# Graph network, two layers: a new order inside the attention stage, early loads, and a shared home for gathered rows

## The chip, the cores and the metric

The kernel runs on one core of one Trainium2 chip. Its time is device microseconds of one execution, from a median of several runs. The core has TensorE (PE: matmuls and transposes, its weight loads shown as PEld), VectorE (DVE), ScalarE (ACT), GpSimd (POOL, which also issues the indirect DMAs) and SyncE (SP, which issues the plain loads and stores). Each engine works through its own instructions in program order; semaphores couple them.

## What is computed

There are 100000 nodes with 256 features and 25000 edges sorted by target. Cut to what matters:

```python
# layer 0
h_fwd, h_rev = x @ W_forward.T, x @ W_reverse.T
messages = h_fwd[src] * direction[:, 0:1] + h_rev[src] * direction[:, 1:2]
scores   = leaky_relu(einsum('ef,hf->eh', messages, attn))          # 4 heads
e        = exp(scores - scores.max(axis=0))
out0     = [segment_sum(messages * e[:, h] / segment_sum(e)[dst]) for h in heads]
x = layernorm(x + out0)
# layer 1
ee = edge_attr_64 @ W_edge.T;  m = x @ W_n2m.T
q, k, v = (m @ W.T + b for W, b in (q, k, v));  e = ee @ We.T
alpha = segment_softmax(sum(q[dst] * (k[src] + e)) * scale)
out   = segment_sum((v[src] + e) * alpha)
x_r   = m @ Wskip.T + bskip
beta  = sigmoid(concat(out, x_r, out - x_r) @ Wbeta.T)
x = layernorm(x + (beta * x_r + (1 - beta) * out) @ W_m2n.T)
```

Only nodes that are the target of an edge need the attention; all others need a dense path of their own.

## The kernel before, in words

It has four stages, each a block of its own with a barrier of all engines at its end.

The **setup** prepares folded weights, index tables and mask rows.

The **node stage** (lines 498 to 926) runs over 196 groups of 512 nodes and writes every node's output as if it had no edges. Beside that, once for every four groups, it gathers a chunk of source rows (49 chunks of 512 edges), turns them into messages, stores the gathered rows in `src_rows`, and scatters each target's position into the table `place`. When its loop is over, POOL issues the first `EARLY` = 8 calls of `find` (lines 455 to 467 hold `gather`, `scatter`, `find`): each is one indirect DMA that looks 128 source nodes up in `place`. There are 196 of them in the kernel; `AHEAD` = EARLY + 49 + 8 = 65 are done before the attention stage.

The **segment stage** (lines 928 to 1085) runs over the 49 chunks: ACT weights messages with their exponentials, PE turns them, DVE scans them along the edges with a mask (segment sums), PE turns them back, DVE divides and adds the target's own row, and SP stores the sum to `touched`. POOL gathers those own rows (`fetch`, four indirect DMAs a chunk) into `s_rows`, which it first sets to zero, and issues one `find` a chunk and eight at the end. After its loop SP issues the first loads of the attention stage: source rows, edge attributes and mask rows of four chunks, then, when all stores have landed, the target rows of four chunks.

The **attention stage** (lines 1092 to 1568) goes over the chunks in the opposite direction. A chunk passes through it in steps: `pipeline(engine, 49, (fn, lag), ...)` has, in step s, each listed function called for chunk s - lag, in the order in which they are listed, and this list is the engine's program order. POOL's list is unrolled: `move` (four gathers of touched rows), the first half of `write` (two scatters of output rows), `rstds` (one power operation, for which DVE's variances must be there), the second half of `write`, `find_rest` (the remaining finds, 2.6 a chunk in the mean). What the change concerns are the lists of PE (line 1320), ACT (line 1412) and DVE (line 1566): on PE `source` turns the normalised source rows, `scores` sums q times k over a head, `outputs` makes the output rows from `a_mix_T`; on DVE `score` forms q times k (`a_product_T`), `mix_difference` and `mix_both` form `a_mix_T`; on ACT `gate_exp` is the first of three functions for beta. The waits are in each function's `sem_wait` lines.

## Time and profile before

| | us |
|---|---|
| median of three runs | 2423.95 (2421.99 to 2426.95) |
| the profiled execution | 2432.11 |
| its span, first to last instruction | 2429.4 |
| busy: PE, DVE | 2117.4 (87%), 2152.4 (89%) |
| busy: ACT, POOL | 1796.4 (74%), 1925.2 (79%) |
| granted TensorE clock, mean | 0.920 of full |

The profile page gives busy times over the whole span, the span in 40 slices, the chain of work that ended last, the costliest groups of instructions and the DMA issues. A busy share over the whole span mixes four stages that have different limits, so the views by stretch of time say more: the stage table, the timeline around each barrier, and waits and groups within the attention stage. "Idle before <- X" is the time in which an engine had nothing to do just ahead of an instruction, and what it waited for.

### The profile page before, as it was taken

Reading aid. Unit: us, or ns where it says so; the run is one execution under the profiler, and the core shown is the slowest. Engines: PE = TensorE matmul, PEld = TensorE weight load, DVE = VectorE, ACT = ScalarE, POOL = GpSimd, SP = SyncE. Lnnn points to the kernel's source line nnn. Section 1 sums busy time; section 2 is a strip of 40 time slices with the busy share of each in tenths; the row PEclk is TensorE's granted clock in tenths of the full one; section 3 lists DMA queues with packets and bytes.
Section 4 is the critical chain, followed back from the end, with each engine's and each line's share of the span. In section 5 each row is a group of like instructions: output and inputs, shape, how many; then the busy total and the mean of one; then the engine's idle time right before and its main releaser. Section 6 shows DMA issues by size and latency. Waiting matters only on the chain.

```text
span 2429.4 us, 45412 instructions
## 1 busy us (share of the span) xinstructions
PE 2117.4 (87%) x9364; PEld 1406.9 (58%) x9364; DVE 2152.4 (89%) x6432; ACT 1796.4 (74%) x5199; POOL 1925.2 (79%) x1852
## 2 busy tenths in 40 slices
PE   2999999999999999994888782799999999999995
PEld 1677777777777777673565551455555555555553
DVE  3899999999999999994999994788898988989883
ACT  0899998999999999996555551477777777777774
POOL 1889989889998988997777775778877777777754
PEclk9999999999999999997655755799999999999997
DMA  1677777777777777763555554233333333333311
GB/s 62 191 250 246 241 236 247 250 242 250 237 243 246 249 244 246 238 238 117 160 166 166 167 167 161 92 117 108 119 114 105 128 104 129 104 125 108 104 41 38
DMA packets 185952, 412.81 MB, mean 170 GB/s; under 512 B 67077, under 2 KB 90648, under 8 KB 185884
## 3 DMA queue, kind: packets, MB, share of 16 engines
q1 hardware_dynamic: 135060, 335.15, 40.8%
q0 software_dynamic: 50176, 76.79, 11.6%
q8 instruction: 20, 0.33, 0.1%
q14 instruction: 48, 0.39, 0.1%
q10 hardware_dynamic: 648, 0.15, 0.0%
HBM read 258.09 MB, written 180.12 MB: 180 GB/s over the span
## 4 chain that ended last, share of the span: by engine, by line
DVE 24%; PE 16%; issue 7%; POOL 3%; DVEq 1%; ACT 1%; SPq 0%; DMA 0%; POOLq 0%; ACTq 0%
DVE s_running L1020 5%; DVE a_stats L1482 4%; PE banks L1315 4%; PE banks L1071 4%; DVE a_running_weight L1530 2%; DVE s_running_exp L1022 2%; DVE a_target_T L1459 2%; DVE a_top L1442 2%; PE banks L1317 2%; PE banks L1073 2%; PE banks L1262 2%; PE banks L1248 2%; DVE a_mix_T L1543 1%; POOL chunk_rows L457 1%; DVE a_beta_difference L1537 1%
## 5 line engine op out<-in xcount | busy, mean ns | idle before, releaser
L890 ACT ACTIVATE node_squares<-node_x 128x256 bf16<-128x256 f32 x784 | 317.5, 407 | 84.4 <-DVE node_x L646 84.1
L810 PE MATMUL banks<-w_out,node_xrT 128*128 128x257 f32 x1568 | 371.8, 380 | 0.1
L810 PEld LDWEIGHTS banks<-w_out,node_xrT 128*128 128x128 f32 x1568 | 297.8, 190 | 125.0 <-issue 93.6
L646 DVE SCALAR_TENSOR_TENSOR node_x<-banks,node_beta,chunk_rows 128x256 f32<-128x256 f32 x784 | 338.8, 477 | 11.1 <-ACT node_beta L875 7.3
L731 POOL TENSOR_TENSOR node_rstd<-node_var,node_power 128x8 f32<-128x8 f32 x196 | 329.6, 1682 | 18.0 <-DVE m_index L664 5.3
L1055 ACT ACTIVATE s_weighted<-msgs,s_exp 128x64 f32 (+1 forms) x784 | 192.4, 333 | 146.3 <-DVE s_exp L1009 146.3
L609 DVE BATCH_NORM_STATS2 node_stats<-chunk_rows 128x6 f32<-128x256 f32 x784 | 273.4, 410 | 6.9 <-DMA chunk_rows<-in_x 6.9
L457 POOL DMA_INDIRECT places_found<-place,srcr_i x196 | 231.5, 1181 | 58.9 <-issue 57.7
L461 POOL DMA_INDIRECT out<-a_out,first_i x196 | 211.8, 1081 | 64.7 <-issue 53.3
L794 PE MATMUL banks<-ident,chunk_rows 128*128 128x128 f32 x1568 | 214.8, 280 | 55.1 <-DVE chunk_rows L633 55.0
L457 POOL DMA_INDIRECT m_rows<-in_x,m_index x196 | 212.2, 1083 | 50.5 <-issue 24.7
L457 POOL DMA_INDIRECT chunk_rows<-touched,places_found x196 | 199.5, 1018 | 65.0 <-issue 58.2
L457 POOL DMA_INDIRECT s_rows<-in_x,last_i x196 | 202.9, 1035 | 60.1 <-issue 59.2
L461 POOL DMA_INDIRECT place<-m_value,m_place_index x196 | 206.2, 1052 | 47.6 <-issue 25.0
L633 DVE TENSOR_SCALAR chunk_rows<-chunk_rows,node_mean_var,node_rstd 128x256 f32<-128x256 f32 x588 | 238.3, 457 | 0.0
L794 PEld LDWEIGHTS banks<-ident,chunk_rows 128*128 128x128 f32 x1568 | 170.6, 142 | 89.5 <-DVE chunk_rows L633 83.2
L802 PE MATMUL banks<-node_xT,w_qx 128*128 128x512 f32 x392 | 201.7, 596 | 0.0
L863 ACT ACTIVATE node_xT<-banks 128x1024 f32<-128x1024 f32 x196 | 197.3, 1007 | 5.3 <-PE banks L794 5.3
L803 PE MATMUL banks<-node_xT,w_qx 128*128 128x512 f32 x392 | 201.1, 594 | 0.0
L750 POOL TENSOR_SCALAR node_out<-node_x,node_rstd 128x256 f32<-128x256 f32 x392 | 199.4, 516 | 0.6
L904 ACT ACTIVATE node_out<-node_x,node_rstd 128x256 f32<-128x256 f32 x392 | 177.1, 505 | 2.8 <-POOL node_rstd L741 2.8
L1315 PE MATMUL banks<-w_out,a_mix_T 128*128 128x256 f32 x392 | 124.6, 400 | 59.2 <-DVE a_mix_T L1543 55.6
(226 smaller groups left out, 5294.1 us busy)
## 6 DMA issues: line engine op xcount, KB each, us to landing
chunk_rows<-in_x SPq DMA_DIRECT2D x196, 512.0 KB
out<-node_out SPq DMA_DIRECT2D x195, 512.0 KB, 2.7
src_rows<-m_rows SPq DMA_DIRECT2D x49, 512.0 KB, 4.2
touched<-s_total SPq DMA_DIRECT2D x49, 512.0 KB, 3.0
chunk_rows<-src_rows SPq DMA_DIRECT2D x49, 512.0 KB, 3.5
chunk_rows<-touched SPq DMA_DIRECT2D x49, 512.0 KB, 4.6
s_mask<-mask_rows SPq DMA_DIRECT2D x49, 128.0 KB, 4.4
a_mask<-mask_rows SPq DMA_DIRECT2D x49, 128.0 KB
```

Of the source, the lines that this page charges most:

```text
L457: nc.gpsimd.indirect_dma_start(o, None, table, bass.IndirectOffsetOnAxis(index, 0), bounds_check=bound, oob_is_err=False).then_inc(s, 16)
L461: nc.gpsimd.indirect_dma_start(table, bass.IndirectOffsetOnAxis(index, 0), i, None, bounds_check=bound, oob_is_err=False).then_inc(s, 16)
L609: last = v.bn_stats(st[:, slot % 2, j, :], xin[:, slot, j, :])
L633: last = v.tensor_scalar(x1[:, slot, j, :], xin[:, slot, j, :], mv[:, slot % 2, j, 0:1], rstd[:, slot % 2, j:j + 1], ALU.subtract, ALU.mult)
L646: last = v.scalar_tensor_tensor(x2[:, slot, j, :], banks[:, 4 + j, 0:D], beta[:, slot, j:j + 1], x1[:, slot, j, :], ALU.mult, ALU.add)
L731: g.tensor_tensor(rstd[:, h, :], var[:, h, :], power[:], ALU.pow).then_inc(rstd_ready, 1)
L794: last = t.transpose(banks[:, k, j * P:(j + 1) * P], x1[:, slot, j, k * P:(k + 1) * P], ident[:])
L802: t.matmul(banks[:, 2, :], w_qx[:, 0, M:2 * M], xT[:, slot % 2, 0, :], start=True, stop=False)
L803: t.matmul(banks[:, 2, :], w_qx[:, 1, M:2 * M], xT[:, slot % 2, 1, :], start=False, stop=True).then_inc(xrp_ready, 1)
L810: last = t.matmul(banks[:, 4 + j, 0:D + 1], xrT[:, slot % 2, j * P:(j + 1) * P], w_out[:], start=True, stop=True)
L890: a.activation(sq[:, slot, j, :], x2[:, slot, j, :], ACT.Square, accum_out=ssq[:, slot, j:j + 1]).then_inc(ssq_ready, 1)
L1315: t.matmul(y, mix[:, cols], w_out[:, 0:D], start=True, stop=False)
```

## The change

In all three loops below a list's order is the program order of that engine, and a lag one lower with a place at the end of the list means the same sequence of chunks, only ahead of `outputs` and not behind it.

- PE: `source` and `scores` come at the end of a step, just ahead of `outputs`; before, they opened the following step, behind it.
- DVE: `score` comes ahead of `mix_difference` and `mix_both`; before, it was the last of its step.
- ACT: `gate_exp` comes ahead of `parts_over` and `exps`.
- `find`: none at the end of the node stage, one a chunk and five (before: eight) behind the segment loop, the rest (142, before 131) in the attention stage, 2.8 a chunk (before 2.6).
- The gathered rows of the segment stage lie in the half of `chunk_rows` that the node stage used; their zeroing is gone. `edge` is set in the setup and not in the segment stage.
- SP issues source, edge and mask loads of chunks 0 to 3 within the segment loop, at its chunks 4 to 7; behind the loop only the target rows of chunk 0 are left; those of chunks 1 to 3 are issued at the beginning of the attention stage.

```diff
-        EARLY = 8
-        AHEAD = EARLY + CH + 8
+        AHEAD = CH + 5
...
                 g.memset(fill[:], int(NONE)).then_inc(fill_set, 1)
+                g.memset(edge[:], 0.0).then_inc(edge_set, 1)
+                pool.wait_ge(edge_set, 1)
+                g.memset(edge[:, :, :, R:R + 1], 1.0).then_inc(edge_set, 1)
...
                 pool.wait_ge(placed, 16 * G * CH)
-                for k in range(EARLY):
-                    find(k, last_node)
...
-            rows = SS("s_rows", [P, U, G, D])
+            rows = chunk_rows_sb[:, 1]
...
-                g.memset(rows[:], 0.0).then_inc(zeroed, 1)
-                g.memset(edge[:], 0.0).then_inc(edge_set, 1)
-                pool.wait_ge(edge_set, 1)
-                g.memset(edge[:, :, :, R:R + 1], 1.0).then_inc(edge_set, 1)
...
                 def find_first(c, slot, turn):
-                    find(EARLY + c, last_node)
+                    find(c, last_node)
                 unrolled(CH, (fetch, 0), (find_first, 0))
-                for k in range(EARLY + CH, AHEAD):
+                for k in range(CH, AHEAD):
...
                     sp.dma_start(mask[:, slot, :], m.partition_broadcast(P)).then_inc(s_mask_in[slot], 16)
+                    if isinstance(c, int) and U <= c < 2 * U:
+                        load_source(sp, c - U, slot)
+                        load_edge(sp, c - U, slot)
+                        load_mask_rows(sp, c - U, slot)
...
                 pipeline(sp, CH, (load_mask, 0), (keep, 4))
-                for c in range(U):
-                    load_source(sp, c, c)
-                sp.wait_ge(edge_set, 2)
-                for c in range(U):
-                    load_edge(sp, c, c)
-                    load_mask_rows(sp, c, c)
                 for s in range(U):
                     sp.wait_ge(stored[s], 16 * len(range(s, CH, U)))
-                for c in range(U):
-                    load_target(sp, c, c)
+                load_target(sp, 0, 0)
...
                 def load_rows(c, slot, turn):
                     if isinstance(c, int) and c < U:
+                        if c > 0:
+                            load_target(sp, c, slot)
                         return
...
-                    reach = lambda c: min(AHEAD + 13 * c // 5 + min(c, 7), T)
+                    reach = lambda c: min(AHEAD + 14 * c // 5 + min(c, 8), T)
...
-                pipeline(pe, CH, (source, 2), (scores, 4), (gates, 5), (target, 2), (values, 4), (queries, 3), (keys, 3),
-                         (skips, 3), (edges, 1), (outputs, 5))
+                pipeline(pe, CH, (gates, 5), (target, 2), (values, 4), (queries, 3), (keys, 3),
+                         (skips, 3), (edges, 1), (source, 1), (scores, 3), (outputs, 5))
...
-                pipeline(act, CH, (take_skips, 4), (take_source, 2), (take_edges, 2), (squares, 6), (parts_over, 4), (exps, 4),
-                         (gate_exp, 5), (gate_log, 5), (gate_beta, 5), (take_queries, 3), (final, 6), (normalise_source, 1),
+                pipeline(act, CH, (take_skips, 4), (take_source, 2), (take_edges, 2), (squares, 6), (gate_exp, 5), (parts_over, 4), (exps, 4),
+                         (gate_log, 5), (gate_beta, 5), (take_queries, 3), (final, 6), (normalise_source, 1),
                          (den_log, 4), (reciprocals, 4))
...
-                         (scan, 4), (scan_weight, 4), (mix_difference, 5), (mix_both, 5), (messages, 4),
-                         (differences, 4), (score, 3))
+                         (scan, 4), (scan_weight, 4), (score, 3), (mix_difference, 5), (mix_both, 5), (messages, 4),
+                         (differences, 4))
```

## Rows read from the trace of the kernel before

**Rows 1.** Stage table: stretch, its length, busy PE, PEld, DVE, ACT, POOL, clock, DMA, GB/s
```profile
1126.00:1143.00 17.00, 0.00 (x0) 0.00 (x0) 0.21 (x2) 1.23 (x2) 8.18 (x8) 0.50 0.12 38
1143.00:1482.00 339.00, 268.98 (x1176) 189.06 (x1176) 314.45 (x391) 192.41 (x784) 261.99 (x254) 0.59 0.54 160
1482.00:1509.00 27.00, 1.08 (x4) 0.72 (x4) 0.32 (x2) 1.28 (x1) 7.98 (x13) 0.50 0.69 236
1600.00:2323.00 723.00, 671.06 (x2544) 376.37 (x2543) 650.10 (x1560) 534.37 (x1151) 575.75 (x475) 1.00 0.35 114
2323.00:2430.00 107.00, 76.40 (x261) 42.40 (x259) 60.20 (x116) 61.83 (x148) 48.30 (x42) 0.88 0.11 38
```

**Rows 2.** Timeline, POOL, from node to segment stage: start, duration, idle before
```profile
1126.14 1.17 POOL L457 DMA_INDIRECT places_found<-place,srcr_i  x1 [0.17 <-issue]
...
1135.45 1.00 POOL L457 DMA_INDIRECT places_found<-place,srcr_i  x1 [0.30 <-issue]
1143.14 3.51 POOL L959 MEMSET s_rows<- 128x4096 f32 x1 [6.69 <-POOLq L135]
```

**Rows 3.** Timeline, SP: the last node store, and the loads behind the segment loop
```profile
1126.00 0.31 SPq L588 DMA_DIRECT2D out<-node_out  x1
...
1481.90 2.27 SPq L478 DMA_DIRECT2D chunk_rows<-src_rows  x4
...
1493.69 3.71 SPq L482 DMA_DIRECT2D chunk_rows<-touched  x4
```

**Rows 4.** The page's DMA issues: count, size, median us from issue to landing
```profile
out<-node_out SPq DMA_DIRECT2D x195, 512.0 KB, 2.7
...
touched<-s_total SPq DMA_DIRECT2D x49, 512.0 KB, 3.0
...
chunk_rows<-touched SPq DMA_DIRECT2D x49, 512.0 KB, 4.6
```

**Rows 5.** Timeline, last DVE sum of the segment stage, first POOL gather of the attention stage
```profile
1480.28 1.22 DVE L1041 TENSOR_TENSOR s_total<-s_ratio,s_rows 128x1024 f32<-128x1024 f32 x1
...
1502.10 1.01 POOL L457 DMA_INDIRECT chunk_rows<-touched,places_found  x1 [3.50 <-DMA chunk_rows<-touched]
```

**Rows 6.** DVE's first operation of each attention step, 1600 to 2323: durations, first and last start
```profile
L1441 DVE COPY a_top<-a_top x42: 153/154/155, 1599.9 to 2322.4; 128x1 f32<-128x1 f32 x42
```

**Rows 7.** Waits 1600 to 2323, DVE and then PE: total us, times, longest
```profile
DVE a_top L1441 <- PE banks L1262: 37.4, 42, 1.4
DVE a_message_T L1551 <- ACT a_reciprocal L1401: 23.9, 41, 0.9
...
PE banks L1315 <- DVE a_mix_T L1543: 47.4, 41, 1.7
PE banks L1294 <- ACT a_exp_z L1369: 3.5, 6, 0.8
```

**Rows 8.** Groups, POOL, 1600 to 2323: busy us, mean ns; idle before and its releasers
```profile
L461 POOL DMA_INDIRECT out<-a_out,first_i x164 | 176.3, 1075 | 45.5 <-issue 45.5
L457 POOL DMA_INDIRECT chunk_rows<-touched,places_found x164 | 166.9, 1018 | 52.0 <-issue 49.7 <-DMA places_found<-place,srcr_i 2.3
L457 POOL DMA_INDIRECT places_found<-place,srcr_i x106 | 138.9, 1310 | 32.4 <-issue 31.1 <-ACT a_normal L1409 1.2
L1214 POOL TENSOR_TENSOR a_rstd<-a_var,a_power 128x12 f32<-128x12 f32 x41 | 94.7, 2310 | 17.5 <-DVE a_var L1508 17.2
```

**Rows 9.** Timeline, POOL, the power operations of three steps that follow each other
```profile
1799.25 2.30 POOL L1214 TENSOR_TENSOR a_rstd<-a_var,a_power 128x12 f32<-128x12 f32 x1 [1.03 <-DVE a_var L1508]
...
1817.19 2.33 POOL L1214 TENSOR_TENSOR a_rstd<-a_var,a_power 128x12 f32<-128x12 f32 x1
...
1834.89 2.30 POOL L1214 TENSOR_TENSOR a_rstd<-a_var,a_power 128x12 f32<-128x12 f32 x1 [0.35 <-DVE a_var L1508]
```

**Rows 10.** Timeline, last steps of the attention stage: a PE operation, a DVE operation
```profile
2377.19 1.10 PE L1294 MATMUL banks<-a_target_T,w_qx 128*128 128x512 f32 x2 [0.71 <-ACT a_exp_z L1369]
...
2386.95 0.15 DVE L1441 COPY a_top<-a_top 128x1 f32<-128x1 f32 x1 [2.29 <-PE banks L1262]
```

More of the change, by code:

```diff
@@ L214, in gnn_kernel @@
             pe_step, dve_step, pool_step, ld = (sem(n) for n in ("setup_pe", "setup_dve", "setup_pool", "setup_loads"))
-            pads, fill_set = sem("pads_set"), sem("fill_set")
+            pads, fill_set, edge_set = sem("pads_set"), sem("fill_set"), sem("edge_set")
             n_loads = [0]
@@ L947, in gnn_kernel @@
             fetched, s_mask_in, stored = sems("s_rows_in"), sems("s_mask_in"), sems("s_stored")
-            edge_set = sm("s_edge_set")
-            (exps_ready, zeroed, weighted, turned_in, scanned, back_ready, den_ready, rec_ready, ratio_ready,
-             total_ready) = (sm("s_" + n) for n in ("exps", "zeroed", "weighted", "turned", "scanned", "back",
+            (exps_ready, weighted, turned_in, scanned, back_ready, den_ready, rec_ready, ratio_ready,
+             total_ready) = (sm("s_" + n) for n in ("exps", "weighted", "turned", "scanned", "back",
              "den", "rec", "ratio", "total"))
@@ L958, in _ @@
                 last_node = g.to_reg(N - 1)
-                g.memset(rows[:], 0.0).then_inc(zeroed, 1)
-                g.memset(edge[:], 0.0).then_inc(edge_set, 1)
-                pool.wait_ge(edge_set, 1)
-                g.memset(edge[:, :, :, R:R + 1], 1.0).then_inc(edge_set, 1)
                 def fetch(c, slot, turn):
                     sem_wait(pool, total_ready, c, back=U)
-                    if c == 0:
-                        pool.wait_ge(zeroed, 1)
                     pool.sem_inc(issued, 1)
```

## The prediction

> **What bounds the kernel now.** I read the stage table first, then the timeline around each barrier, then waits and groups within the attention stage. The reader is to see three things.
>
> First, two stretches in which no compute engine works. From 1126 to 1143 only eight indirect DMAs of POOL are there, from 1482 to 1509 little more than loads, with DMA 0.69 busy [rows 1]. The node and segment stages themselves aren't touched by the order lists; the segment stage is DVE's (314.45 of 339 us busy) [rows 1].
>
> Second, a steady step of the attention stage takes (2322.4 - 1599.9) / 41 = 17.62 us [rows 6]. DVE and PE wait for each other in it: DVE 37.4 + 23.9 us in 41 steps, 1.50 a step, so its own work is 16.12; PE 47.4 + 3.5 + 1.1 that the view calls issue, 1.27 a step, so its own work is 16.35 [rows 7]. PE can't begin `outputs` before DVE's mix, and DVE can't begin the next scan before `scores`, which PE runs behind `outputs`. That is the loop which the change cuts.
>
> Third, POOL. In these 41 steps its true waits are 17.2 + 2.3 + 1.2 = 20.7 us, the rest of its idle time being the 0.3 us between indirect DMAs, which it can't save. So POOL's own step is 17.62 - 0.50 = 17.12 us [rows 8]. It is the longest of all, though the page has it at 79%, below PE and DVE.
>
> **The change, part by part.**
>
> *End of the node stage.* POOL's eight finds run from 1126.14 to 1136.45, and the next stage begins at 1143.14 - 0.35, some 6.3 us behind the last of them [rows 2]. Without them POOL is through at 1126.0. If the same 6.3 us still follow POOL's last operation, the gain is the finds' 10.3 us; if they follow only from fresh indirect DMAs, SP ends the stage: its last store is issued at 1126.00, lands at about 1128.7 [rows 3, 4], and with 1.2 us for the barrier (from SP's last issue, ended at 1497.4, to 1498.6, where POOL begins its wait of 3.50 us for the first gather [rows 3, 5]) the gain is 13. Nearest is the row of this very place, so I take 11.
>
> *Begin of the segment stage.* POOL no longer spends 3.51 us on zeroing and about 1.1 on `edge` [rows 2]. Its gathers run ahead of DVE, which is busy from the first scan on, so this is worth nothing here; it costs nothing in the setup, where POOL has nothing else to do.
>
> *End of the segment stage.* DVE's last sum ends at 1481.5; the first gather of the attention stage starts at 1502.10: 20.6 us [rows 5]. In between SP issued 12 us of source, edge and mask loads (1481.90 to 1493.69) and four target loads [rows 3]. Afterwards: store issued at +0.4, landed at +3.4 [rows 4], target load of chunk 0 issued at once and landed 3.0 to 4.6 us later [rows 4], so the gather starts at about +7.5: gain 13, bounds 11 (landing as late as in the crowded queue of before) to 14. POOL's tail isn't in the way: it begins 5 us earlier and has three finds (3.9 us) less, so it ends before DVE does. The moved loads aren't free: their issues, 12 us of SP, now stand ahead of `keep` and of the next mask loads in steps 4 to 7. They are hidden by SP's idle time (two issues in a 6.6 us chunk) and by four buffers, some 26 us of slack; the DMA engines go from 0.54 to nearly full for those four chunks. If this cover fails, DVE waits for gathered rows, at most 3 us. The target loads of chunks 1 to 3 have over 9 us until their gathers. Cost taken: 0.
>
> *Steady steps.* With `source` and `scores` ahead of `outputs`, PE has 1.74 us of work while DVE forms the mix, and with `score` ahead of the mix the product is there in time; `outputs` then ends PE's step, while DVE goes on with messages, differences, normalise and the next scan, for which `scores` is long done. ACT's reciprocal gets 0.6 us more before DVE asks for it, and `gate_exp`, pulled up, is done before PE's `queries` want its bank. So DVE and PE fall to 16.1 and 16.35 back to back. Added waits: behind `source` on PE now stands `outputs`, which has to wait for ACT's normalise; ACT gets to it 3.5 us after POOL's power operation, where PE is still at `edges` or just past it. What is late next is POOL. Its step goes up by 0.2 finds of (138.9 + 31.1) / 106 = 1.60 us [rows 8], to 17.12 + 0.32 = 17.44. From below: in the step that opens at 1817.19 without any wait POOL does a full round with three finds and is ready at 1834.54 (0.35 us ahead of 1834.89), 17.35 us, whereas the round from 1799.25, which had waited for DVE, took 17.94 with the same work [rows 9]. When POOL is always the late one, all rounds are of the first kind: four in five with three finds and one with two, 17.35 - 0.2 x 1.3 = 17.09. Between 17.09 and 17.44 I take 17.2, nearer to the row of the late round. Gain 41 x 0.42 = 17 us, bounds 7 and 22.
>
> *Ramp and tail.* Steps before 1600 gain some DVE and PE waits, but POOL does one find more in each of two early steps: 2 us, bounds 0 and 4. In the last steps POOL has no finds, PE is the bound, and DVE waits 2.29 us for scores behind outputs, PE 0.71 us for ACT's exponential [rows 10]. The latter goes three times, one step more falls by 1 us, and the last chunk's chain starts 2.3 us earlier: 5 us, bounds 3 and 7.
>
> **Sum.** 11 + 0 + 13 + 17 + 2 + 5 = 48 us. The profiled execution, 2432.11 with a span of 2429.4, would become 2384; it stands 8.2 us above the median of the runs, and from that median the forecast is 2423.95 - 48 = 2376 us, with 2362 to 2388 by the bounds.
>
> **Rivals.**
>
> A. POOL keeps its pace. DVE's two-operand and normalise operations now stand back to back in POOL's find phase, and finds there take 1.31 us in the mean where the cheapest rows are at 1.00 [rows 2, 8]. If every round is like that from 1799.25, a step costs 0.8 x 17.94 + 0.2 x 16.34 = 17.62: no gain in steady steps, and 11 + 13 + 2 + 4 = 30 in all, 2394 us. For it: the slow finds. Against: the round of 17.35. The Trainium skill's page "SBUF — State Buffer", section "Who interferes with whom", says that VectorE and GpSimd share a port pair as an exclusive lock, taken in full by VectorE's two-port modes, while plain two-input operations only block GpSimd's reads; by it packing VectorE tighter can't make POOL's total stall larger, since the same operations run, and it leans to the forecast over A.
>
> B. POOL's collisions go. If the finds fall where DVE does scans, they cost 1.00 + 0.30, and 2.8 of them 3.64 where 2.6 now cost 4.16: 17.12 - 0.52 = 16.6, close to PE's 16.35. Gain 41 x 1.02 = 42; with 11, 13, 2 and 6 it is 74, 2350 us. Against: the finds come 2.8 us behind the power operation in every round, just as DVE's two-operand block does.
>
> C. Slower than before: the granted clock. It is 0.50 to 0.59 through both barriers and the segment stage [rows 1] and has to come back to full in the attention stage. A chunk's PE work of 16.35 us at the full level is up to 32.7 at the half level, 15.5 over the forecast's step. If it stays low for more than three chunks beyond what it does now, the 48 us are gone; with five, 2376 + 78 = 2454 us. Against: 1600 to 2323 is at 1.00 [rows 1], and the change shortens PE's idle stretches.
>
> D. The order lists do what they say, but a barrier hides the rest: POOL needs about as long from its last indirect DMA as SP did, so one of the two barrier terms falls to 3 us. Then 38 to 40 us, 2385 us.
>
> **Numbers.** Forecast 0.54, A 0.20, B 0.17, D 0.05, C 0.04. The predicted time is the likeliest case's, 2376 us. The range reaches from B's time to a little past A's, 2351 to 2400. About 0.2% is what can be told from no change. Faster 0.95 (all but C and a remnant), within 0.2% 0.01, slower 0.04.
>
> **What would show it.** In the profile after: the stretch without compute between node and segment stage is some 6 us instead of 17, that before the attention stage some 12 instead of 27; DVE's wait for `scores` and PE's wait for `a_mix_T` nearly gone; POOL's power operation never waiting for DVE's variance, ACT and DVE waiting for it instead; a step of 17.2 us. Waits of `a_rstd` for DVE at steps near 16.5 speak for B, finds of 1.4 us and a step of 17.6 for A, a clock under 1 beyond the first chunks for C. The prediction fails first if POOL's round under the new order isn't that of the late rows.

## The result

The changed kernel takes 2386.65 us (median of 4 runs, 2384.61 to 2388.76) against 2425.45 us of the kernel before in the same session (4 runs, 2421.99 to 2432.29). The ratio is 0.9837 with a 95% interval of 0.9813 to 0.9861, so it is 38.8 us faster. The forecast was 2376, its own range 2362 to 2388, the stated range 2351 to 2400. The two profiled executions, 2432.11 and 2388.76 us, have spans of 2429.4 and 2387.0 us, 42.4 apart, and that difference is what the traces have to account for. It is larger than 38.8 because the profiled execution of the kernel before lies 6.7 us above its median and that of the kernel after only 2.1.

The stage table of the profile after shows the same stretches as [rows 1] (length, busy PE, PEld, DVE, ACT, POOL, clock, DMA share, GB/s):

```profile
1126.00:1132.00 6.00, 0.00 (x0) 0.00 (x0) 0.25 (x2) 1.35 (x4) 0.00 (x0) 0.50 0.28 96
1132.00:1475.00 343.00, 260.77 (x1180) 185.50 (x1180) 314.54 (x391) 192.97 (x785) 259.36 (x254) 0.64 0.56 172
1475.00:1500.00 25.00, 3.18 (x15) 2.57 (x14) 8.69 (x42) 3.98 (x7) 18.32 (x17) 0.50 0.35 122
1500.00:1520.00 20.00, 12.13 (x36) 7.59 (x35) 10.13 (x31) 5.15 (x9) 16.66 (x14) 0.56 0.24 71
1520.00:1560.00 40.00, 37.96 (x141) 20.11 (x140) 37.04 (x97) 26.57 (x48) 27.34 (x25) 1.00 0.36 114
...
1570.00:2278.00 708.00, 663.83 (x2551) 378.64 (x2550) 652.15 (x1562) 529.79 (x1151) 574.58 (x484) 1.00 0.36 116
2278.00:2387.00 109.00, 77.50 (x261) 43.83 (x260) 59.54 (x116) 60.97 (x146) 48.34 (x43) 0.86 0.11 38
```

The stretch without compute at the first barrier is now 6 us instead of 17. The segment stage is as long as it was and is still DVE's (busy 314.54 us of 343). In the steady stretch PE is busy 0.94 of the time where it was 0.93: the same work goes into a little less time, and there are still gaps.

The timeline around the two barriers (start, duration, what), from which the first two terms are read as in [rows 2, 3, 5]:

```profile
1125.82 0.31 SPq L590 DMA_DIRECT2D out<-node_out  x1
...
1131.46 1.78 SPq L977 DMA_DIRECT2D s_mask<-mask_rows  x4
...
1132.29 1.18 POOL L459 DMA_INDIRECT chunk_rows<-in_x,last_i  x1 [6.49 <-issue]
...
1468.93 1.22 DVE L1031 TENSOR_TENSOR s_total<-s_ratio,chunk_rows 128x1024 f32<-128x1024 f32 x1
...
1477.09 1.00 POOL L459 DMA_INDIRECT chunk_rows<-touched,places_found  x1 [2.74 <-DMA chunk_rows<-touched]
```

DVE's last sum begins at 1468.93 instead of 1480.28, 11.35 us earlier. From it to the first gather of the attention stage it is 8.16 us instead of 21.82, another 13.66. The side after is firm: in the eight profiles that have this barrier and no lookups added ahead of it, this one among them, it is 7.9 to 8.2 us. The side before is less so: in the two profiles below that leave this stretch as it was (the order lists alone, and the old lists with the power on ACT) it is 19.23 and 19.62 us, and the gain against them would be 11.1 and 11.5.

The steady steps, DVE's first operation in 42 of them (shortest, median and longest duration, first and last start), to be set beside [rows 6]:

```profile
L1433 DVE COPY a_top<-a_top x42: 139/148/152, 1570.4 to 2276.8; 128x1 f32<-128x1 f32 x42
```

(2276.8 - 1570.4) / 41 = 17.23 us a step instead of 17.62. The waits of that stretch (us in total, times, longest us), which answer to [rows 7]:

```profile
ACT a_out L1376 <- POOL a_rstd L1206: 58.5, 40, 2.8
...
PE banks L1240 <- ACT a_normal L1401: 44.2, 34, 2.4
...
DVE a_shift L1467 <- POOL a_rstd L1206: 37.7, 33, 2.4
...
DVE a_message_T L1543 <- ACT a_reciprocal L1393: 6.8, 34, 0.3
...
POOL a_rstd L1206 <- DVE a_var L1500: 0.3, 1, 0.3
```

and POOL's groups there (busy us, mean ns, idle before and its releasers), which answer to [rows 8]:

```profile
L463 POOL DMA_INDIRECT out<-a_out,first_i x164 | 173.7, 1059 | 45.4 <-issue 45.1 <-DVE a_var L1458 0.3
L459 POOL DMA_INDIRECT chunk_rows<-touched,places_found x163 | 165.0, 1013 | 50.3 <-issue 50.3
L459 POOL DMA_INDIRECT places_found<-place,srcr_i x116 | 141.2, 1217 | 35.4 <-issue 33.3 <-ACT a_normal L1401 2.1
L1206 POOL TENSOR_TENSOR a_rstd<-a_var,a_power 128x12 f32<-128x12 f32 x41 | 94.9, 2314 | 1.0 <-DVE a_var L1500 0.3
```

This is the picture of a queue that has become the bound. POOL's power operation waited 17.2 us for DVE's variance before; now it waits 0.3 us, in all 41 steps together. DVE's wait for `scores` and PE's for the mix are gone, and in their place DVE, ACT and PE all wait for the power: PE at one remove, through ACT's normalise.

The account of the 42.4 us, each from the rows above and those of before ("first listed step" is the first of the 42 starts of DVE's `a_top`, "last listed step" the last of them):

| piece | before | after | gain | predicted |
|---|---|---|---|---|
| up to DVE's last sum | 1480.28 | 1468.93 | 11.35 | 11 |
| last sum to first gather | 21.82 | 8.16 | 13.66 | 13 |
| first gather to first listed step | 97.8 | 93.3 | 4.5 | 2 |
| 41 steady steps | 722.5 | 706.4 | 16.1 | 17 |
| last listed step to the span's end | 107.0 | 110.2 | -3.2 | +5 |
| sum | | | 42.4 | 48 |

### The profile page after: what moved, and what is told of

Its sections match the earlier page's. It is cut to its first block and busy times, and to the rows that moved or that the text cites. A ratio compares the mean times of both kernels' runs of the same rounds, so it can differ in the third digit from the quotient of the medians.

```text
span 2387.0 us, 45435 instructions
## 1 busy us (share of the span) xinstructions
PE 2099.6 (88%) x9364; PEld 1405.1 (59%) x9364; DVE 2153.3 (90%) x6432; ACT 1791.0 (75%) x5199; POOL 1911.0 (80%) x1851
## 5 line engine op out<-in xcount | busy, mean ns | idle before, releaser
L890 ACT ACTIVATE node_squares<-node_x 128x256 bf16<-128x256 f32 x784 | 317.5, 407 | 82.9 <-DVE node_x L648 82.5
L459 POOL DMA_INDIRECT places_found<-place,srcr_i x196 | 222.5, 1135 | 59.1 <-issue 56.6
L459 POOL DMA_INDIRECT chunk_rows<-in_x,last_i x196 | 204.7, 1045 | 65.9 <-issue 65.9
L794 PEld LDWEIGHTS banks<-ident,chunk_rows 128*128 128x128 f32 x1568 | 171.0, 142 | 89.2 <-DVE chunk_rows L635 82.9
L1061 PE MATMUL banks<-ident,s_weighted 128*128 128x128 f32 x392 | 91.5, 410 | 79.7 <-DVE s_running_exp L1012 64.7
```

Source lines behind the costliest of these rows:

```text
L459: nc.gpsimd.indirect_dma_start(o, None, table, bass.IndirectOffsetOnAxis(index, 0), bounds_check=bound, oob_is_err=False).then_inc(s, 16)
L794: last = t.transpose(banks[:, k, j * P:(j + 1) * P], x1[:, slot, j, k * P:(k + 1) * P], ident[:])
L890: a.activation(sq[:, slot, j, :], x2[:, slot, j, :], ACT.Square, accum_out=ssq[:, slot, j:j + 1]).then_inc(ssq_ready, 1)
```

## The experiments

Theory P: after the change POOL's queue sets every steady step, and PE's own 15.96 us lies underneath. Rival Q: the order lists themselves (PE's new waits behind ACT's normalise) set it. A third question was what became of the gain at both ends of the attention stage. A lookup is one `find`, a write one of the scatters of output rows. All ratios are to the kernel before in runs of the same session, whose medians were 2430.6, 2425.8 and 2427.0 us; steps are counted as above.

**Half of the change: the order lists alone.** The kernel before with the new lists for PE, ACT and DVE:

```diff
- pipeline(pe, CH, (source, 2), (scores, 4), (gates, 5), (target, 2), ... (edges, 1), (outputs, 5))
+ pipeline(pe, CH, (gates, 5), (target, 2), ... (edges, 1), (source, 1), (scores, 3), (outputs, 5))
```
(and likewise `gate_exp` on ACT and `score` on DVE)

> The kernel before with the three order lists of the change alone (PE, ACT, DVE); finds, loads and gathered rows as before. Theory P (POOL holds the steady steps once the lists are changed): a round of POOL has 2.6 finds, 17.35 us with three and 16.05 with two, so a step of 0.6 x 17.35 + 0.4 x 16.05 = 16.83 instead of 17.62, 32 us less in 41 steps, with 5 us of the first steps 2425 - 37 = 2388 us. Rival Q (the way from ACT's normalise over source to outputs holds the step at 17.2 whatever POOL does): 17.2 a step, 2425 - 22 = 2403 us.

Measured: 2395.63 us, ratio 0.9854 (0.9838 to 0.9871): 35.5 us faster by the ratio, 35.0 by the medians.

```profile
L1441 DVE COPY a_top<-a_top x42: 140/145/149, 1589.8 to 2283.3; 128x1 f32<-128x1 f32 x42
```

That is 16.91 us a step, less than with the whole change (17.23). Beyond the first ten steps or so each has either 3 lookups and 17.33 us or 2 and 16.05, and there are 11 lookups fewer in the stage. P had expected 16.83 us a step and 37 us in all, Q 17.2 and 22: the step and the gain are close to P's. The absolute 2388 us isn't met because the kernel before itself took 5 us more beside this run (2430.6) than the 2425 assumed.

**The other half: everything but the lists.** The kernel after with the three old lists.

> The changed kernel with the three order lists of before: only the early loads, the dropped zeroing and the new places of the finds. P: the two stretches without compute give 11.3 + 13 = 24 us; the steady steps carry 0.2 finds more, 0 to 0.32 us each, 0 to 13 us back: 2401 to 2414 us, nearest 2408. Q: POOL has slack, nothing back: 2401 us.

Measured: 2416.14 us, ratio 0.9936 (0.9919 to 0.9953): 15.6 us faster by the ratio, 14.5 by the medians. P had expected 11 to 24 us, Q 24: the gain is within P's range.

```profile
L1433 DVE COPY a_top<-a_top x42: 153/153/155, 1575.1 to 2300.9; 128x1 f32<-128x1 f32 x42
...
2301.75 1.00 POOL L459 DMA_INDIRECT chunk_rows<-touched,places_found  x1 [2.45 <-DMA places_found<-place,srcr_i]
```

The two barriers give their 25 us here too, but steps are 17.70 us, 0.08 more than before, and behind the last of them POOL waits 2.45 us for the last lookup to land. By the ratios the halves add up to 51.1 us where the whole gives 39.5, by the medians to 49.4 where it gives 38.8. So the parts get in each other's way by some 11 us. The change takes 11 lookups off the ends of the earlier stages and puts them into the attention stage, 10 of them into the 41 listed steps. With the old lists this makes the 41 steps 3.3 us longer (722.5 to 725.8). With the new ones, where POOL is the bound and a lookup costs 17.33 - 16.05 = 1.28 us, it makes them 12.9 longer (693.5 to 706.4). The 9.6 us between the two are most of what is missing; the stretch ahead of the steps, 1.3 us longer with the new lists (92.0 to 93.3) and 0.2 with the old (97.8 to 98.0), has another 1.1. On top of the order lists the edges' work is thus worth almost nothing: by the two profiled spans (2387.9 and 2387.0) 1 us, by the ratios 4 (their intervals overlap).

**The exponential of the gates back in its old place.** The kernel after with `gate_exp` behind `exps` on ACT.

```diff
- (squares, 6), (gate_exp, 5), (parts_over, 4), (exps, 4), (gate_log, 5)
+ (squares, 6), (parts_over, 4), (exps, 4), (gate_exp, 5), (gate_log, 5)
```

> The changed kernel with ACT's gate_exp back behind exps. P: in the steady steps POOL is late anyway, nothing changes there; in the last chunk the gap no longer waits for gate_exp (0.5 us and more), in three steps PE waits 0.7 us again: within 3 us of 2387. Rival: gate_exp is what frees PE, and the steady steps lose 0.3 to 0.5 us each: 2399 to 2407 us.

Measured: 2389.9 us, ratio 0.9829 (0.9813 to 0.9845): no difference that can be told from the whole change. The listed steps run from 1570.5 to 2276.9, the same 17.23. ACT's order at this place doesn't matter here.

**The power off POOL.** The kernel after with POOL's power replaced by a logarithm and an exponential on ACT, behind `gate_beta`.

```diff
- g.tensor_tensor(rstd[:, h, :], var[:, h, :], power[:], ALU.pow).then_inc(rstd_ready, 1)
...
+ a.activation(lvar[:, 0:i.shape[1]], i, ACT.Ln).then_inc(lvar_ready, 1)
+ act.wait_ge(lvar_ready, w + 1)
+ a.activation(o, lvar[:, 0:i.shape[1]], ACT.Exp, scale=-0.5).then_inc(rstd_ready, 1)
```

> The changed kernel with POOL's power operation (2.3 us a step) replaced by a logarithm and an exponential on ACT, 12 columns each, behind gate_beta. P: POOL's round falls to about 14.8 us, and the step to PE's own 16.0 (the two free steps of the changed kernel were 15.7 and 15.8 by DVE, 15.96 by PE): 41 x (17.23 - 16.05) = 48 us less, 2387 - 48 = 2339 us. Q: ACT now has more to do ahead of normalise, the step stays at 17.2 or above: 2387 us or more.

Measured: 2331.4 us, ratio 0.9584 (0.9568 to 0.96). The steps, and the stage table of the steady stretch:

```profile
L1439 DVE COPY a_top<-a_top x42: 139/146/149, 1572.8 to 2226.9; 128x1 f32<-128x1 f32 x42
...
1573.00:2228.00 655.00, 655.00 (x2546) 378.66 (x2545) 642.16 (x1559) 537.92 (x1231) 467.87 (x443) 1.00 0.41 125
```

15.95 us a step, and PE is busy for 655.00 of 655.00 us. That is the floor beneath POOL, and P's answer; with the same order lists in place, Q falls. The time is 8 us under the expected one; 5.3 of them lie between the first gather and the first listed step (88.0 us instead of 93.3), since POOL is relieved there too.

**The lookups out of the attention stage.** Is it the number of POOL's issues, or the place of the power on POOL? The kernel after without the lookups of this stage (142 of them, not 143 as the expectation says). What they would have found is missing, so the gathers of later chunks take the places found for earlier ones (`c % 12` for `c`), fetch other rows than they should, and never wait for a late lookup:

```diff
- for k in range(reach(c), reach(c + 1)):
-     find(k, last_node)
+ pass
...
- gather(chunk_rows_sb[:, 0, slot, G - 1 - j, :], touched, place_of[:, c * G + j:c * G + j + 1], last_place, moved[slot])
+ k = c % 12 * G + j
+ gather(chunk_rows_sb[:, 0, slot, G - 1 - j, :], touched, place_of[:, k:k + 1], last_place, moved[slot])
```

> The kernel after with the place lookups that POOL issues inside the attention stage left out (143 of them; the row gathers of the later chunks use places found for earlier chunks, so those rows are the wrong ones). The power stays on POOL. Theory P, POOL's queue binds: with 2.8 lookups of 1.3 us or more fewer a step POOL's own step falls from 17.2 to about 13.6 us, TensorE's 15.96 us is what is left, so 41 steps save about 52 us (17.23 to 15.97), and the step 44 to 45 (19.33 us, with a wait of 2.3 us for the last lookup to land) falls to about 16: about 2334 us against 2387. Rival Q, it is the power's place and its latency on POOL that bind, not the number of issues: steady steps stay above 17 us and the time above 2380.

Measured: 2321.22 us, ratio 0.9568 (0.9552 to 0.9583).

```profile
L1433 DVE COPY a_top<-a_top x42: 142/147/155, 1563.8 to 2217.7; 128x1 f32<-128x1 f32 x42
...
1564.00:2219.00 655.00, 655.00 (x2546) 378.96 (x2545) 642.14 (x1559) 524.95 (x1149) 459.33 (x368) 1.00 0.39 125
```

Again 15.95 us and PE busy without a gap, with the power where it was. POOL's sum of work is the bound, not the power's place. It is 13 us better than expected: the steady steps gave the 52 us, but 7.1 more lie in the stage's begin (from the first gather to the first listed step 86.2 us instead of 93.3) and 7.2 instead of 3.3 in its end (103.0 us instead of 110.2). The begin is taken up below.

**The old lists with the power off POOL.** Do the lists earn anything of their own? The kernel before with the same move of the power to ACT.

> The kernel before with the reciprocal roots of the attention stage moved off POOL to ACT, as Ln and Exp, behind the gates' logarithm; order lists, lookups and stages as before. Does the new order of TensorE's and DVE's lists earn anything of its own once POOL has slack? Theory P, the loop over source transposes, scores and outputs is real: without the power on POOL, POOL's own step falls to some 15.4 us, but steps stay at TensorE's and DVE's loop of the old order, 16.4 to 17.3 us against 15.96 with both: 2432 - 41 x (17.62 - 16.8) = about 2398 us (2375 to 2415). Rival Q, only POOL ever bound the steps: 15.9 to 16.1 us a step, 2432 - 41 x 1.6 - some 3 = 2360 to 2368 us, and the orders earn nothing once the power is off POOL.

Measured: 2418.1 us, ratio 0.9968 (0.9956 to 0.9981). Its steps and the largest of its waits:

```profile
L1447 DVE COPY a_top<-a_top x42: 152/154/155, 1592.7 to 2311.8; 128x1 f32<-128x1 f32 x42
...
ACT a_source_T L1316 <- PE banks L1231: 129.3, 41, 3.2
POOL out L461 <- ACT a_out L1367: 122.5, 40, 4.5
DVE a_top L1447 <- PE banks L1245: 55.0, 41, 1.9
```

17.54 us a step with POOL waiting some 3 us in each for ACT's output: the loop over source transposes, scores and outputs holds the step there by itself, and harder than I had thought (16.8). So the kernel before had two bounds almost on top of each other, the loop at some 17.5 and POOL at 17.1 by the account of [rows 8]. Moving the power alone gives 8 us, the new lists alone 35, both together (with the barriers' work, which alone gives 15) 99: two bounds this close hide each other's price.

**Four lookups earlier.** The kernel after with four more lookups at the end of the segment stage:

```diff
- AHEAD = CH + 5
+ AHEAD = CH + 9
```

> The kernel after with four more lookups issued at the end of the segment stage (CH + 9 instead of CH + 5), so four fewer in the attention stage. If POOL binds there: 4 x 1.28 us less in the steady steps (a step with 3 lookups 17.33 us, with 2 16.05) and about 2 us less at step 44 to 45, where the last lookup is waited for: -7 us. What they cost at the end of the segment stage tells whether POOL's last issue and the idle time behind it (4.97 us between its last issue and the barrier's end) are on the path there: if they are, four issues of 1.1 us put the attention stage's begin off by 4 to 5 us and the sum is about 2384 us; if the stores on SP's queue set that end, nothing comes back and the sum is about 2380 us.

Measured: 2382.43 us, ratio 0.982 (0.9803 to 0.9836), span 2382.9, 4.1 less than the change's. The first gather of the attention stage and the steps:

```profile
1480.34 1.00 POOL L459 DMA_INDIRECT chunk_rows<-touched,places_found  x1 [1.14 <-issue]
...
L1433 DVE COPY a_top<-a_top x42: 143/148/152, 1573.6 to 2278.0; 128x1 f32<-128x1 f32 x42
```

The gather no longer waits for target rows (2.74 us after the change, none here) but starts 3.25 us later: of the four issues' 5.2 us the wait had covered 2. Behind it the gain is 7.3 us, 2.0 in the listed steps (704.4 instead of 706.4) and 5.3 in the rest (104.9 instead of 110.2). The step behind the last listed one falls from 19.33 to 15.76 us and the one after from 17.30 to 15.90: that is what the last lookups, and the wait for their landing, cost there. By its whole time alone the run can't be told from the change (the intervals of the ratios overlap); the pieces of its trace are what is read here.

**The score product ahead of the scans.** In the steady steps after the change there are two kinds of steps with three lookups, 18.0 us up to 1730 us and 17.33 later. There are eight rounds of the slower kind; two of them have two lookups and take 16.7 us instead of 16.05. One POOL write makes the difference:

```profile
1634.65 1.26 DVE L1522 TENSOR_TENSOR_SCAN a_running_weight<-a_decay_weight,a_running_weight 128x512 f32<-128x512 f32 x1
...
1634.80 1.91 POOL L463 DMA_INDIRECT out<-a_out,first_i  x1 [0.30 <-issue]
...
1774.81 1.28 DVE L1522 TENSOR_TENSOR_SCAN a_running_weight<-a_decay_weight,a_running_weight 128x512 f32<-128x512 f32 x1
...
1774.83 0.99 POOL L463 DMA_INDIRECT out<-a_out,first_i  x1 [0.30 <-issue]
```

Where the scan begins 0.15 us ahead of the write, the write takes 1.91 us; where it begins 0.02 us ahead, 0.99. It is so in all writes of the stage that begin near this scan: 9 with the scan 0.14 to 0.15 us ahead take 1.91 or 1.92, 29 with it 0.03 us ahead to 0.06 behind take 0.99, and 5 with it further behind 1.04 to 1.23. In the round of the first pair the write is 0.92 us longer than in that of the second and the three issues behind it are 0.27 shorter in sum, which leaves the 0.65 us of the step. The Trainium skill, page "SBUF — State Buffer", section "Who interferes with whom", describes the port pair that VectorE and GpSimd share as an exclusive lock. It says of VectorE's two-port modes that whoever issues first keeps the other out. Whether this scan holds such a lock is not shown: in both pairs of rows the scan starts first, and only one write is held up. The experiment changes DVE's order:

```diff
- (scan, 4), (scan_weight, 4), (score, 3), (mix_difference, 5)
+ (score, 3), (scan, 4), (scan_weight, 4), (mix_difference, 5)
```

> The kernel after with DVE's score product ahead of the two scans instead of behind them. The first steady steps of the kernel after take 18.0 us with three lookups and a later kind 17.33, with POOL's issues 0.6 us a step longer in the first kind, where a row write of 1.91 us starts just behind a DVE scan. Theory P, that overlap makes the two kinds: the scans now stand elsewhere against POOL's writes, all steady steps are of one kind, and either all at 17.33 (8 steps x 0.67 = 5 us less, 2382 us) or all at 18.0 (about 2408 us), with POOL's issue sum moving alike. Rival Q, the kinds come from POOL's own order of issues and landings and DVE's place plays no part: the same two kinds at the same steps, within 2 us of the kernel after (2387).

Measured: 2413.09 us, ratio 0.9947 (0.9931 to 0.9964). Its steps and POOL's groups of lookups and writes in them:

```profile
L1433 DVE COPY a_top<-a_top x42: 144/148/153, 1568.9 to 2292.1; 128x1 f32<-128x1 f32 x42
...
L463 POOL DMA_INDIRECT out<-a_out,first_i x164 | 180.3, 1099 | 45.4 <-issue 45.4
...
L459 POOL DMA_INDIRECT places_found<-place,srcr_i x116 | 153.1, 1320 | 35.4 <-issue 35.4
```

17.64 us a step. Not all are of one kind, as P had it: they go round in a pattern of five or six, mostly 18.0 and partly 16.8 and 17.3. But the same 116 lookups take 153.1 instead of 141.2 us and the same 164 writes 180.3 instead of 173.7, 18.5 us more on POOL where the 41 steps grew by 16.8. Q, for which DVE's place plays no part, is out: the same operations in another order cost POOL more. How much of the step's growth that is, the run doesn't separate: steps without any lookup also grew (15.5 to 19.0 us against 13.8 to 17.3), so the order has a loop of its own besides.

**No lookups in the first two turns.** The 7 us at the stage's begin in the run without lookups asked for this one. After the change the first two powers of the stage stand behind 3 and 7 lookups. POOL's powers at the stage's begin, after the change:

```profile
1491.12 2.31 POOL L1206 TENSOR_TENSOR a_rstd<-a_var,a_power 128x12 f32<-128x12 f32 x1
...
1503.82 2.31 POOL L1206 TENSOR_TENSOR a_rstd<-a_var,a_power 128x12 f32<-128x12 f32 x1
```

```diff
- reach = lambda c: min(AHEAD + 14 * c // 5 + min(c, 8), T)
+ reach = lambda c: min(AHEAD + 3 * max(c - 2, 0) + min(max(c - 2, 0), 8), T)
```

> The kernel after with POOL's lookups of the attention stage's first two turns (7 of them) put off to later turns; their sum is the same. It tells whether the stage's begin is set by POOL's queue too. In the kernel after the first two powers stand behind 3 and 7 lookups of 1.30 us. Theory P: with none ahead of the third power the first running maximum comes about 6 us earlier (without any lookups at all it came 6.7 us earlier against the stage's begin), and the same 7 lookups cost 7 x 1.28 = 9 us in the steady steps, which POOL binds: in sum 2387 + 3 = about 2390 us (2385 to 2393). Rival Q, the begin is set by transfers or by TensorE's lower clock, which rises at its own time: the first maximum stays within 2 us and the sum is 2394 to 2396 us.

Measured: 2384.21 us, ratio 0.9824 (0.9808 to 0.9841), span 2382.4. The same two powers, and the steps:

```profile
1485.93 2.30 POOL L1206 TENSOR_TENSOR a_rstd<-a_var,a_power 128x12 f32<-128x12 f32 x1
...
1493.57 2.30 POOL L1206 TENSOR_TENSOR a_rstd<-a_var,a_power 128x12 f32<-128x12 f32 x1 [0.17 <-DVE a_var L1500]
...
L1433 DVE COPY a_top<-a_top x42: 142/147/152, 1560.7 to 2278.0; 128x1 f32<-128x1 f32 x42
```

The first listed step comes 9.7 us earlier than after the change (1.4 of them because the first gather does), and the 41 steps take 717.3 us, 10.9 more. What is left is the end, 104.4 us instead of 110.2, because by this formula the last lookup also comes a turn earlier, as in the run with four lookups ahead. P had the trade right (9 us for 6 expected, 10.9 for 8.3 measured from the first gather) and missed the third effect. As a whole the time can't be told from the change's. So POOL's queue sets the stage's begin too; neither transfers nor a clock that rises at its own time held it. The granted clock rose with the work: it is 0.74 in the mean from 1515 to 1520 us after the change, and 0.86 already from 1505 to 1510 here.

**The best version.** The kernel after with the power on ACT and the lookups at 3.2 a turn from the third turn on.

> The kernel after with the reciprocal roots on ACT (as in the run before, 2331 us) and in addition no lookups in the first two turns of the attention stage, 3.2 a turn from then on. POOL has slack in the steady steps here: 8 issues of rows and 3.2 lookups at 1.3 us are 14.6 us of a step of 15.96. Theory P: the begin comes 1.6 us earlier against the stage's begin (46.2 us from the end of POOL's drain to the first maximum with the roots on ACT, 44.6 without lookups), and the lookups put off cost nothing: about 2330 us. Rival Q, POOL falls behind in the turns with four lookups (15.6 us and the collisions) and the steady steps grow to 16.2: about 2339 us.

Measured: 2319.96 us, ratio 0.9559 (0.9543 to 0.9575), 107 us faster than before and 67 us faster than the change.

```profile
L1439 DVE COPY a_top<-a_top x42: 141/148/152, 1559.6 to 2213.7; 128x1 f32<-128x1 f32 x42
```

15.95 us a step, so the lookups cost nothing in them, as P said. From the first gather to the first listed step it is 82.9 us (88.0 with the power on ACT alone): 5 us less, not 1.6. Of the 14.8 us between the two spans (2331.5 and 2316.7) another 1.6 lie in the end; the rest isn't this edit's, since in the profile with the power on ACT alone POOL's last operation of the node stage, the same in both, ended 8 us later than in the other kernels with the new barriers. Why, is open.

## Why the prediction came out as it did

**The mechanism was right, and the main term with it.** The forecast said that DVE and PE would stop waiting for each other and POOL would be late next, at 17.2 us. It is 17.23, POOL's power waits for DVE's variance 0.3 us in 41 steps, and ACT, DVE and PE wait for the power. Taking work off POOL in two different ways bares PE's 15.95 (my estimate of PE's own work was 16.35, so some 0.4 us a step that the view doesn't list as waits must have been lost time). The late round of [rows 9], 17.35 with three lookups, is the round that came: 17.33. The term of 17 us was 16.1.

**Both barrier terms held, the second with some luck.** 11.35 for 11, 13.66 for 13. Against the two other profiles with the old stretch the second is 11.1 and 11.5, the lower end of the bounds. The first can't be pinned closer than to some 3 us either: in eight of the nine profiles with the new barriers DVE's last sum begins between 1466.5 and 1469.6, and in the ninth, the kernel after with the power on ACT, at 1476.8. Some 6.5 us without POOL work remain behind POOL's last operation at the first barrier though it is no longer an indirect DMA, which is the reading I had chosen; the other (13) and rival D fall. The segment stage took the moved loads at no cost, as said: its last sum starts 337.5 us behind the stage's first mask load (1131.46), and it did so before (1142.76 to 1480.28). The granted clock is 0.64 in the mean of the segment stage, 0.50 from 1475 to 1500 us and 1.00, the level of 2.4 GHz, from 1520 on, 50 us ahead of the first listed step, so C didn't happen.

**Rival A and B.** A's mechanism, collisions of POOL's issues with DVE, was there in eight rounds, 8 x 0.66 = 5 us, and then ended. I had thought it all or nothing. My argument against it, that the same DVE operations can't make POOL's total stall larger, doesn't hold: with `score` ahead of the scans the same operations cost 280 issues 18.5 us more. B would have needed lookups at 1.00 us; they are at 1.22.

**The step that failed is the tail.** I took +5 (3 to 7) and it is -3.2. I reasoned with the last four steps, where POOL has no lookups, and passed over the seam between these and the steady steps. Four pieces, from the steps' starts in both traces: the two steps with the least work fell from 14.72 to 13.78 each, +1.9, and the earlier one stayed at 17.3 where I had let PE's 0.71 go; the step of the seam grew from 17.79 to 19.33, -1.5. The wait there for the last lookup to land isn't new. POOL's timeline has it before the change, with the order lists alone, and after the change, in this order:

```profile
2321.55 1.11 POOL L457 DMA_INDIRECT chunk_rows<-touched,places_found  x1 [2.33 <-DMA places_found<-place,srcr_i]
...
2283.75 1.00 POOL L457 DMA_INDIRECT chunk_rows<-touched,places_found  x1 [2.40 <-DMA places_found<-place,srcr_i]
...
2278.77 1.00 POOL L459 DMA_INDIRECT chunk_rows<-touched,places_found  x1 [2.30 <-DMA places_found<-place,srcr_i]
```

What is new is a third lookup in POOL's last turn that has any: with the lists alone that turn has two, and the step is 17.85 us. And the step behind it, 17.3 us after the change, is 15.75 with the lists alone.

Then the last chunk's chain is 2.0 us longer up to the last write (36.6 instead of 34.6), not 2.3 shorter. `scores` of the last chunk is earlier, but PE now runs it ahead of `outputs` of an earlier chunk. So ACT's squares of that chunk come later and hold up the exponentials of the last one. DVE's next operation waited 2.28 us for PE before, and waits 2.76 for ACT now:

```profile
2391.38 0.69 DVE L1514 TENSOR_TENSOR a_weighted_v<-banks,a_decay_weight 128x512 f32<-128x512 f32 x1 [2.28 <-PE banks L1276]
...
2347.45 0.69 DVE L1506 TENSOR_TENSOR a_weighted_v<-banks,a_decay_weight 128x512 f32<-128x512 f32 x1 [2.76 <-ACT a_decay_weight L1356]
```

Counted from DVE's last `a_top`, this operation begins after 6.46 us instead of 4.43, and everything behind it is 2.0 us later. An order that is right in a loop is made for the neighbours that it has there; at the loop's end these are gone. With the lists alone that chain was 1.2 us longer than before, with the old lists it wasn't. Last, the stretch from POOL's last write to the end of the span grew from 7.8 to 9.3 us (the last section).

The half-changes sort these pieces. From the last listed step to the end it is 107.0 us before, 104.6 with the lists alone and 112.9 with the edges alone. So the lists gave 2.4 us of the 5, and the lookups moved into the stage cost 5.6 on top of them (104.6 to 110.2) and 5.9 without them. My tail term had no entry for them at all.

**The ramp was under-sized,** 4.5 for 2: the first three steps went at 15.1 to 15.8 us, PE's and DVE's pace, since POOL was still ahead in its queue; the loop's gain there was 5.2 us. It belongs to the lists: from the first gather to the first listed step it is 92.0 us with the lists alone and 98.0 with the edges alone, 97.8 before. That, too, could have been read from the kernel before, where POOL's lateness needs some steps to build up.

**What I hadn't asked.** The lookups moved into the attention stage came into the steady step at 0.2 a step x 1.60 us, and the sum never set them against what their removal earned. So the whole change looked like two independent gains. The half-changes show that with the order lists in, the rest is worth 1 to 4 us.

**A sum that doesn't come out.** The prediction gives 2362 to 2388 us "by the bounds". Its bounds add up to 10.3 + 11 + 7 + 0 + 3 = 31.3 and 13 + 14 + 22 + 4 + 7 = 60 us, which is 2364 to 2393. The measured 2386.65 lies in both ranges.

Of the 10.65 us between forecast and median, 5.6 are these terms (42.4 for 48). The medians lie 3.6 us closer together than the two profiled spans, and the median of before came out 1.5 us higher than the one the forecast started from; neither is a mechanism.

## What to carry to other kernels

When a change relieves one loop, write down every engine's own step time, waits taken out, and look which comes next; then ask for each moved operation whether it goes onto that queue, because there it costs its full price. A page's busy share hides such a bound: POOL at 0.80 was the bound here, since 0.3 us lie between two indirect DMAs that no one can use. Read the first and last steps of a pipelined loop as their own cases, with the seams to the steady steps.

## What the runs showed of the hardware

**An indirect DMA on POOL has a pitch, not just a duration.** Undisturbed it takes 1.00 us and the next begins 0.30 us later; one more or less in a step that POOL binds is worth 1.28 us. Beside DVE's work it was seen at up to 1.91 us, and whether it is depends on a tenth of a microsecond in the starts: in the trace of the kernel after, all 9 writes with DVE's scan 0.14 to 0.15 us ahead took 1.91 or 1.92, and all 29 with it between 0.03 us ahead and 0.06 behind took 0.99. The Trainium skill's page "SBUF — State Buffer", section "Who interferes with whom", has plain VectorE operations with two inputs in SBUF block only GpSimd's reads. The lookups run beside such operations and take 1.22 us in the mean here: 1.38 in the mean of the 25 beside `a_mix_T` and `a_message_T`, 1.05 in that of the 26 beside `a_product_T`, which has one input in PSUM, and `a_beta_difference`. So an issue isn't free of them; which part of it reads is not shown.

**A block's end costs POOL some microseconds after its last operation.** At the first barrier POOL's last operation is now a computation, and still 6.49 us lie ahead of its next (6.69 behind eight lookups before). At the end of the kernel the stretch from the end of the last write's issue to the end of the span was 7.8 us before and with the lists alone, 9.3 to 9.4 us after the change and in all runs with its lookups unmoved, 9.0 with four of them earlier, 8.5 to 8.6 with the first seven later, and 7.2 without any in the stage. It goes with the lookups and not with the lists. What in them makes it stays open.

**The clock's rise in the stage's begin followed the work.** It was 0.50 from 1475 to 1500 us in three runs (the kernel after, without lookups in the stage, with the first seven put off), and the first listed step still came 7.1 us sooner behind the first gather in the second and 8.3 sooner in the third. PE was busy 3.18, 5.58 and 4.76 us of those 25, and the clock was at 1.00 from 1520, 1515 and 1510 us on. So a rise at a time of its own didn't hold the stage back; what the lower clock cost in those microseconds isn't shown.
